# Delta rule: sums behind the second T product, one state update earlier, TensorE's steps without a loop

## The edit

Three things are changed. On TensorE `square_sums` moves from ahead of `t_step(2)` to behind `project_gate(0)`. On VectorE `state(2)` moves ahead of `norms`. TensorE's 65 steps are one straight piece of code; the loop of 5 rounds goes.

```diff
-    UNROLL = 13
...
                 project_k()
                 from_state(2)
                 z_and_gram(2)
-                square_sums()
                 t_step(2)
                 project_gate(0)
+                square_sums()
                 solve(2)
                 z_and_gram(3)
                 state_and_output(2)
...
-            with pe.Fori(0, (LAST + 1) // UNROLL):
-                for _ in range(UNROLL):
-                    step()
+            for _ in range(LAST + 1):
+                step()
...
                 sums_in()
                 transposed(2)
                 z_copy()
+                state(2)
                 norms()
-                state(2)
                 masked(4, gr_fwd)()
                 residual(3)
                 key_scales(0)
```

## The program it belongs to

```
q = q / (jnp.linalg.norm(q, axis=-1, keepdims=True) + EPS)
k = k / (jnp.linalg.norm(k, axis=-1, keepdims=True) + EPS)
alpha = jax.nn.sigmoid(h @ alpha_w + alpha_b).reshape(bsz, seq, H, DK)
beta = jax.nn.sigmoid(h @ beta_w + beta_b)
def step(s, inp):
    qt, kt, vt, at, bt = inp
    s = s * at[..., None]
    u = jnp.einsum('bhd,bhdv->bhv', kt, s)
    s = s + bt[..., None, None] * (kt[..., None] * (vt - u)[..., None, :])
    out = jnp.einsum('bhdv,bhd->bhv', s, qt)
    return (s, out)
```

## The kernel as it stood

| what | value |
|---|---|
| time, median of 3 runs | 5175.84 us (5160.89 to 5176.58) |
| profiled execution: its time, its span | 5162.64 us, 5160.6 us |
| busy in the span: TensorE, VectorE, ScalarE, GpSimd | 76%, 57%, 34%, 51% |
| the 65 steps, from 1493 to 3906 us of the span | 2413 us, TensorE busy for 2099 us |
| granted TensorE clock over them | 0.96 of full speed |
| granted clock from 2590 to 2740 us, in pieces of 2 us | 1.00, but 0.50 from 2628 to 2634 us and near 2704 us |
| two steps in a row: start of `gram(1)` | 2613.59, 2652.45, 2687.69 us |
| step read below: start of `solve(3)` and of `z_and_gram(4)` on TensorE | 2673.30, 2674.37 us, the latter after 0.52 us idle |

### Profiler output for the unedited kernel

How to read it: one execution, slowest core, us unless ns; L and a number is a source line. 1 busy time by engine, 2 the same in 40 slices (tenths; PEclk the granted TensorE clock), 3 DMA queues, 4 the chain that set the end, 5 groups by cost and what they waited for, 6 DMA issues and landing times. The chain is left out here.

```text
span 5160.6 us, 181702 instructions
## 1 busy us (share of the span) xinstructions
PE 3925.6 (76%) x73332; PEld 3138.6 (61%) x73332; DVE 2954.4 (57%) x8172; ACT 1773.7 (34%) x4061; POOL 2632.5 (51%) x3000
## 2 busy tenths in 40 slices
PE   4679973674058888888888888888886679588695
PEld 2434453564047766677767677666764479477595
DVE  5832277655556655565656566556655645488723
ACT  4722231443023333333333333333333134211163
POOL 2310017614546666666666666666664242477644
PEclk8989986877579999999999999999998889799797
DMA  0030003654000000000000000000000056200154
GB/s 22 2 138 0 0 3 101 189 168 127 25 15 14 11 11 13 11 13 11 14 11 13 11 14 11 13 11 12 13 11 11 18 208 229 85 1 1 61 187 125
DMA packets 129703, 249.33 MB, mean 48 GB/s; under 512 B 24672, under 2 KB 60656, under 8 KB 127344
## 3 DMA queue, kind: packets, MB, share of 16 engines
q1 hardware_dynamic: 98224, 178.93, 10.9%
q0 software_dynamic: 16384, 33.59, 2.2%
q10 hardware_dynamic: 14400, 26.22, 1.4%
HBM read 178.89 MB, written 59.77 MB: 46 GB/s over the span
## 5 line engine op out<-in xcount | busy, mean ns | idle before, releaser
L2597 POOL TENSOR_TENSOR e_kd<-e_kd,e_tail 128x512 f32<-128x512 f32 x325 | 369.0, 1135 | 590.8 <-PE psum L2709 590.6
L2739 PE MATMUL psum<-e_T,e_N 64*64 64x32 f32 x10400 | 407.0, 229 | 70.3 <-remote 34.5
L2739 PEld LDWEIGHTS psum<-e_T,e_N 64*64 64x64 f32 x10400 | 367.8, 142 | 99.6 <-issue 98.8
L2709 PE MATMUL psum<-e_kd,e_k 64*64 64x64 f32 x10400 | 399.7, 230 | 27.6 <-DVE e_AT L3127 26.8
L729 POOL DMA_INDIRECT m_back<-m_rows_out,m_idx x256 | 253.7, 991 | 309.5 <-DVEq L1169 135.3
L2709 PEld LDWEIGHTS psum<-e_kd,e_k 64*64 64x64 f32 x10400 | 364.7, 144 | 36.6 <-issue 36.4
L3133 DVE COPY e_Z<-psum 64x256 f32<-64x256 f32 x325 | 135.8, 418 | 393.2 <-PE psum L2739 391.0
L3022 ACT ACTIVATE e_T<-psum 128x256 f32<-128x256 f32 x325 | 125.9, 387 | 631.9 <-PE psum L2760 631.9
L723 POOL DMA_INDIRECT rows_in<-xn,m_idx x256 | 257.3, 1005 | 143.2 <-issue 76.2
L840 PE MATMUL psum<-m_rowsT,m_w 128*128 128x128 f32 x2304 | 320.4, 299 | 3.1 <-DVE m_h L1145 2.3
L2760 PE MATMUL psum<-e_Z,e_TT 64*64 64x32 f32 x8320 | 296.0, 221 | 28.6 <-DVE e_Z L3133 21.8
(11 more groups left out here) (464 smaller groups left out, 10743.2 us busy)
## 6 DMA issues: line engine op xcount, KB each, us to landing
m_w<-in_m_w SPq DMA_DIRECT2D x88, 516.0 KB, 5.8
m_w<-in_m_w SPq DMA_DIRECT2D x224, 129.0 KB
m_rows<-rows_in SPq DMA_DIRECT2D x100, 256.0 KB, 3.8
m_rows_out<-m_out ACTq DMA_DIRECT2D x100, 256.0 KB, 2.2
m_w<-in_m_w SPq DMA_DIRECT2D x88, 259.0 KB, 3.7
e_w<-in_e_w SPq DMA_DIRECT2D x66, 321.0 KB, 3.0
rows_in<-xn SPq DMA_DIRECT2D x6, 2048.0 KB, 23.5
m_wd<-in_m_wd SPq DMA_DIRECT2D x3, 2048.0 KB, 8.1
```

Of the source, the lines that this page charges most:

```text
L2597: return g.tensor_tensor(both_odd(dst[:], m), both_odd(src[:], m), gate.unsqueeze(1).broadcast_to((P, 2, nb, m)), ALU.mult)
L2709: r = pe.matmul(c.psum[half(h), G_, chunk(u)], keys[half(h), chunk(u)], both_odd(gated[half(h), :, chunk(u)], 1 << l), start=True, stop=True)
L2739: r = pe.matmul(c.psum[half(1 - h), Z_, u * HC:(u + 1) * HC], N[half(h), l - 1, chunk(u)], even(T[half(h), chunk(u)], 1 << l), start=True, ...
```

## Timing with the edit

Run time went up by 1.5%.

The changed kernel took 5249.48 us (median of 8 runs, 5233.64 to 5253.06) against 5171.22 us for the kernel before (8 runs, 5153.32 to 5176.58): a ratio of 1.0153, 95% interval 1.0137 to 1.0169. It is slower, by some 79 us; the prediction said slower, by about 22.

What follows compares the result with a forecast made beforehand. TensorE was taken as the fullest engine. 65 steps x 0.75 us = +49, less 12 to 20 for the loop, +30 to +35, less some 10 for half clock: likeliest 5198 us, 8 in 10 between 5135 and 5245.

Steps and rivals of the forecast that it cites:

- two gains: TensorE's 0.96 us wait for the state in each step goes, and the loop's returns go, 12 to 20 us in all.
- TensorE is some 0.75 us late from there on: From `z_and_gram(4)` on, each step runs 0.75 us late after the late `solve(3)`; 65 steps give +49 us.
- The second T product: `t_step(2)` on TensorE, in the sums' old place, starts near 2664.8, after ScalarE's copy of Z ends at 2664.66.
- The idle time of 0.52 us: TensorE's idle time ahead of `z_and_gram(4)`, said to absorb part of `solve(3)` moving from 2673.3 to 2674.7.
- about as far as their slack goes: On GpSimd, `carry(4)` and what follows it slip by over 2 us, about their slack.
- The gain from the state: With `state(2)` no longer behind `norms` on VectorE, the 0.96 us that `from_state(3)` waits for the state go.
- The gain from the loop: Four returns of TensorE's loop at 3.04 us each and a half-clock stretch go: 12 us, perhaps 20.
- 10 us for less time at half clock: More TensorE idle time may shorten half-clock stretches, which cost 1.9 us a step; some 10 us taken off.
- strongest rival: TensorE, idle over a microsecond more per step, is at half clock half as often: 60 us back, 5145 us; faster 0.25.

## Looking back

### Why the prediction was right in its direction and wrong in its size

**What was right.** The prediction said that moving the sums behind `t_step(2)` and `project_gate(0)` would make the 2.90 us power on GpSimd start about 2.5 us later, that `norms`, the fourth mask and the third residual behind it on VectorE would hold the solve of the last state block, and that this would outweigh two gains. That is the main cause of the measured 79 us. With the sums moved and nothing else, the kernel took 5375 us against 5155. With the power replaced by an addition of 0.22 us, which leaves out the square root, the changed kernel fell from 5249 to 5126 us, and the kernel before with the same edit stayed at 5148 us beside 5155. The power is not all: with the power short, the changed kernel's shortest step was still 0.65 us longer than that of the kernel before with only the state moved (34.93 against 34.28 us), because the second T product waits 1.39 us where the sums had waited 0.74. That is some 33 us of the time, and the late power 107 us by the ratios to the kernel before (1.0153 and 0.9946).

**The step that failed: "TensorE is some 0.75 us late from there on", times 65 is 49 us.** In steps at full clock TensorE ended 1.8 to 2.0 us late: the shortest of the 64 steps in the trace went from 35.07 to 37.03 us, which over 65 steps is 127 us. The term was mis-sized in three places.

- The second T product was put at 0.39 us behind the old start of the sums. It waits for ScalarE's copy of Z, which ended 15.77 us into the step (2582.30 + 0.38 - 2566.91), and started 0.40 us after that, not 0.14: 16.17 against 15.51, 0.66 us late. So the power started at 20.29 us of the step where 20.0 had been forecast, and the residual, with 2.7 us of VectorE work in between as forecast, ended at 26.04 instead of 25.7.
- The idle time of 0.52 us ahead of the next product was taken off properly, but the shift to take it from was 1.8 us at the solve (24.40 to 26.19), not 1.4, so 1.25 us were left there (25.47 to 26.72). The forecast had 0.88 by its own terms, and rounded that down to 0.75.
- GpSimd's later pieces were said to slip "about as far as their slack goes". They slipped further. The keys' carry of level 5 started 2.71 us late (26.95 to 29.66) and came to lie beside a VectorE product of two operands that had run alone before; that product took 1.37 us instead of 0.69. From the fourth to the fifth level TensorE lost another 0.33 us, waiting for VectorE's mask, which stands behind that product, and to the end of the step another 0.22. That the slower product is all of the 0.33 us was not tested; with only the state moved it is slower too (median 1.13 us), in a kernel that is faster than the one before.

**The gain from the state.** The prediction counted 0.96 us of waiting that would go. The wait went, and the state's new place alone, without the late sums, gave 53 us (5102 against 5155 us; ratio 0.9895). Beside the late sums it matters more: with the sums moved alone the ratio is 1.0426, with the state first and no loop added 1.0153, so the two take off 2.7%, some 140 us, of which the loop is at most a tenth. With the sums moved alone TensorE waits 3.11 us for a state that stands behind the late norms. It made up for part of the loss, not for all, because `norms` has more behind it than the state.

**The gain from the loop.** 12 to 20 us were forecast; the loop taken out alone gave 7 us by the ratio (0.9987, interval 0.9972 to 1.0001) and 10 by the medians.

**The clock.** The prediction took off 10 us for less time at half clock (0.50 of full speed, 1.2 of 2.4 GHz, the lower of the two levels), and named as its strongest rival that more idle time would halve that time and make the kernel faster. The granted clock over the steps went the other way, from 0.96 to 0.94. Still the steps lost less over the shortest one: on average 1.40 us after (38.43 - 37.03) and 2.14 before (37.21 - 35.07), 0.2 of it from the loop's returns. So of the 127 us, about 47 are given back, loop included, and 80 remain, which is the measured loss. By the trace's record of the granted clock, the steps spent 201 us at half clock before and 273 after, but a microsecond of it cost about 0.62 us before ((64 x 2.14 - 13 for the loop's returns) / 201) and 0.33 after (64 x 1.40 / 273). The other kernels fall in with these: 0.6 to 0.7 where the power is hidden or short, and 0.35 with the residual moved ahead of `norms` in the changed kernel, where it is late (201 us at half clock). So half clock costs about half as much where VectorE's late chain holds TensorE. That TensorE would have waited there anyway is the likely reason, but was only argued; and why the changed kernel spent more time at half clock is open.

**The range.** 5135 to 5245 us missed 5249 because its upper end had room for only about 1.2 us a step, (5245 - 5176 + 12) / 65, while the step's forecast of 0.75 us was the sum of several starts and slacks on four engines, each good to some tenths, and each repeated 65 times.

### What to carry to other kernels

A wait is removed by moving a piece only if the piece's consumers have slack: follow the moved piece's result over the other engines to the place where it is needed, and ask what stands behind that place in each engine's order. Here the move did not even remove the wait of 0.75 us on TensorE (the piece that took the place waited 1.39), and it made a chain come 2.8 us later whose long step (2.90 us on GpSimd) had been hidden with only some 0.3 to 0.5 us to spare. When one cause hides another, as the late power hid the later T product, the smaller one shows only once the larger is taken out. Changes put together should be timed one by one: the state's new place was worth 53 us alone, and the whole that it came in lost 79.

### What the runs showed of the hardware

**VectorE and GpSimd slow each other.** VectorE's product of the normed keys with the tile `e_be` reads two tiles in the state buffer. In the kernel before it took the same time in all 66 cases (shortest, median and longest in ns):

```profile
L3198 DVE SCALAR_TENSOR_TENSOR e_kqn<-e_kn,e_be x66: 691/692/694, 1486.9 to 3904.0; 128x512 f32<-128x512 f32 x66
```

In the changed kernel, where GpSimd's carry of level 5 comes later and often lies beside it:

```profile
L3196 DVE SCALAR_TENSOR_TENSOR e_kqn<-e_kn,e_be x66: 692/784/1371, 1489.4 to 3986.3; 128x512 f32<-128x512 f32 x66
```

Its mean rose from 0.69 to 0.92 us. In one step it started at 2596.80 us and took 1.37. GpSimd's operation that had begun before it (at 2596.57 us) kept its length of 1.06 us, and the next, which began at 2597.58 us while the product ran, took 1.07 us, where its median is 0.64. The Trainium skill, page "SBUF — State Buffer", section "Who interferes with whom", says that a VectorE instruction with two inputs in the state buffer contends with a GpSimd instruction that reads it. By that rule, the trace agrees: 1.37 us beside GpSimd's reads, 0.69 us alone.

**TensorE's loop return.** Each of the four returns of a loop of 13 long steps left TensorE idle for 3.0 to 3.5 us (3.04 in one, 13.2 in all), and without the loop these waits are gone. The Trainium skill, page "Advanced Engine Details and Errata", section "Control Flow Timing", gives about 108 ns for a compare-and-branch. The trace has 3.0 us or more for the whole return; the measurement decides what a return costs here, and which part of it is the branch no run here shows.
